# Squares for the norms moved from GpSimd to ScalarE and VectorE, and the addition of beta to VectorE, in an attention and feed-forward layer on eight cores

## Chip, cores and metric

One Trainium2 chip, all 8 cores, each with two of the 16 sequences. The metric is the device time in microseconds of the slowest core.

## What is computed

```python
x = x + attn(layernorm(x))          # 16 x 2048 x 1024, f32
x = x + ffn(layernorm(x))
# attn(x, Wq, Wk, Wv, Wo, gamma, beta), 16 heads of 64
q, k, v = (einsum('bsd,hde->bhse', x, W) for W in (Wq, Wk, Wv))
scores = where(causal, einsum('bhse,bhte->bhst', q, k) / sqrt(64), -inf)
out = einsum('bhst,bhte->bhse', softmax(scores), v)
y = x + heads(out) @ Wo
return (y - mean(y)) * rsqrt(var(y) + 1e-3) * gamma + beta
# ffn(x): weights are integers times 1/127, hidden size 3072
return (silu(x @ wg.T) * (x @ wu.T)) @ wd.T
```

In both lines the x under the function is layer-normed with eps 1e-5.

## The kernel before

Each core takes its 4096 tokens in 8 chunks of 512 (four 128-token tiles each; chunks 0 to 3 are the first sequence). The first half of the program is attention, stage g for chunk g. A stage is a row of steps: 8 pairs of heads times 4, 8, 12 or 16 key tiles (`ntiles`, L76). Two steps are a duo. For each duo TensorE makes the scores of two steps (L482), ScalarE their exponentials with a bias for each pair of heads (L882), VectorE multiplies the causal mask onto the tiles of the diagonal (L760), and TensorE takes the values (L502) and the sums (L515) of the duo before. At the end of a pair VectorE copies the values out of PSUM (`an`, L745), at the end of a stage ScalarE makes the reciprocals of the sums (L866, L870).

Between scores and values of a duo stand portions of other work, the groups of the list `FILL` (L30): q and k projections (eight of each per chunk), v projections, t (transposing the normed tokens), b (spreading the reciprocals, 4 short matmuls), w (the output projection of the chunk before), nq and nk (column sums of the squares of q and k) and s. Groups q0 to q3 and k0 to k3 belong to the next chunk, q4 to q7 and k4 to k7 to the stage's own. `portions` (L134) spreads them over the duos in proportion to width. All groups alternate between two PSUM banks: group f waits until group f - 2 is emptied (`emptied`, L388). Which engine empties is fixed by `on_act` (L169): ScalarE empties q, k and v ahead of stage 0 and in stages 0, 1, 4 and 5, and v also in 2 and 6; otherwise VectorE does (L619, L621, L624). Every engine goes through the same list in the same order in its own queue: exponentials or masks of the duo first, then what belongs to the groups that ended in it (`after`).

The norms bound the scores, so that the exponentials have a bias. GpSimd squares each q and k group from its bf16 copy in SBUF into one of four slots of `sqb` (L935); four squares are one norm group for TensorE (L453), VectorE reduces the result (L651, L655), and s ends it. ScalarE's exponentials of a new half of the heads wait for the bias.

For each token tile of the chunk before, VectorE adds the residual to the w groups (L644), takes statistics (L577, L584), subtracts the mean and multiplies with gamma (`ln3_a`, L675), ScalarE makes the reciprocal root (L813, L815), and VectorE makes the new x from it and `xr` (`ln3_x`, L683). GpSimd has by then added beta to `xr` (L941; semaphore xb). Statistics and the second norm follow (`ln2_s`, `ln2_z`, L700), whose bf16 result goes through DRAM. The first norm of later chunks is `stats1` and `z_of` (L603).

GpSimd's queue also issues the DMAs of all weights, which cast them to bf16; those of the feed-forward half from stage 7 on, when the space is free. SyncE's queue moves tokens.

The second half, from 1086 us, is the feed-forward part: 24 hidden blocks of gate (L545) and up (L551) matmuls, Silu on ScalarE (L894), the product on VectorE (L786), then the down matmuls (L566, L800). The w and b groups and the norms of the last chunk are done during its first chunk by the lists `TAIL`, `TAIL_DVE` and `TAIL_ACT`.

SBUF: `sqb` has 4 KB a partition and `odd` (scratch for the sums, L749) 1 KB behind it; `inv` has the 1 KB ahead of `sqb`.

Of the kernel before, what the change touches and what calls it, by code (L numbers as in the profile page):

```python
# [8 lines left out]
F32 = mybir.dt.float32  # L9
# [11 lines left out]
NCH = 8  # L21
# [191 lines left out]
def build_program():  # L213
# [37 lines left out]
    z2b = at("z2b", [128, D], BF16, 200704)  # L251
    pb = [at("pb%d" % i, [128, 2, 512], BF16, 202752 + 2048 * i) for i in range(NPB)]
    inv = at("inv", [128, 512], BF16, 210944)
    sqb = at("sqb", [128, 4, 512], BF16, 211968)

    odd = at("odd", [128, 256], F32, 216064)
    cb = at("cb_s", [128, 1384], BF16, 217088)
    cf = at("cf_s", [128, 138], F32, 219872)
    small = at("small", [128, 118], F32, 220448)
# [76 lines left out]
    with ExitStack() as stack:  # L336
# [42 lines left out]
                    g0.sem_clear(sem)  # L379
        block = ent(nc.Block())  # L380

        @block.tensor
        def _(pe):
            n = Tally()
# [26 lines left out]
            def fill(g, kind, i, lo, hi):  # L411
                if not here(g, kind, i):
                    return
                f = GROUP_NO[g, kind, i]
                if lo == 0 and f > 2:
                    emptied(f - 2)
                bank = fbank[f % 2]
                if kind in ("q", "k"):
                    w = wq if kind == "q" else wk
                    if lo == 0 and g <= 0 and chunk_of(g, kind, i) == 0:  # L420
                        pe.wait_ge(d_w[i + (8 if kind == "k" else 0)], 16)
                    if lo == 0 and (kind, i) == ("q", 0):
                        all_emptied(GROUP_NO[g, "t", 3])
                    project(lambda dc: w[:, i, dc, :], lambda dc: zt[:, dc, :], lo, hi, bank)
                elif kind == "v":
                    half, t = divmod(i, 4)
                    if lo == 0 and g <= 0 and chunk_of(g, kind, i) == 0:
                        for j in range(4):
                            pe.wait_ge(d_w[16 + 4 * half + j], 16)
                    project(lambda dc: zt[:, dc, 128 * t:128 * t + 128],  # L430
                            lambda dc: wv[:, half, dc, :], lo, hi, bank)
                elif kind == "w":
                    t, half = divmod(i, 2)
                    if lo == 0 and i == 0:
                        all_emptied(GROUP_NO[g, "b", 7])
                        if g == 1:
                            pe.wait_ge(S.d_wo, 128)
                    project(lambda p: an[:, aent(g - 1, p), 128 * t:128 * t + 128],
                            lambda p: wo[:, p, 512 * half:512 * half + 512], lo, hi, bank)
                elif kind == "b":  # L440
                    if i == 0:
                        pe.wait_ge(S.inv, g)
                        if g == 1:
                            pe.wait_ge(S.d_ce, 16)
                    for j in range(4):
                        r = slice(32 * j, 32 * j + 32)
                        last = pe.matmul(bank[r, :], esel(i)[:, r], inv[:], start=True, stop=True,
                                         tile_position=(0, 32 * j), skip_group_check=True)
                    last.then_inc(S.fmm, 1)
                elif kind in ("nq", "nk"):  # L450
                    pe.wait_ge(S.sq, 4 * norm_no(chunk_of(g, kind, i), kind, i) + 4)
                    for j in range(4):
                        last = pe.matmul(bank[32 * j:32 * j + 32, :], heads32, sqb[:, j, :], start=True,  # L453
                                         stop=True, tile_position=(0, 32 * j), skip_group_check=True)
                    last.then_inc(S.fmm, 1)
                elif kind == "s":
                    pe.wait_ge(S.vs, n("vs", 4 if chunk_of(g, kind, i) % 4 else 3))
                    pe.matmul(bank[:, 0:8], neg16, bexp[:, 8 * i:8 * i + 8], start=True,
                              stop=True).then_inc(S.fmm, 1)
                elif kind == "t":  # L460
                    if lo == 0:
                        pe.wait_ge(S.zd, 4 * (g + 1) + i + 1)
                    tb = bank[:].bitcast(BF16)
                    for dc in range(2 * lo, 2 * hi):
                        last = pe.transpose(tb[:, 128 * dc:128 * dc + 128],  # L465
                                            zb[:, i, 128 * dc:128 * dc + 128], ident)
                    if hi == 4:
                        last.then_inc(S.fmm, 1)
# [103 lines left out]
        def _(v):  # L572
# [39 lines left out]
            def evac(g, kind, i):  # L612
# [2 lines left out]
                c = chunk_of(g, kind, i)  # L615
                bank = fbank[f % 2]
                v.wait_ge(S.fmm, f)
                if kind == "q":
                    v.tensor_copy(qb[:, qent(c, i), :], bank[:]).then_inc(S.fed, 1)  # L619
                elif kind == "k":  # L620
                    v.tensor_copy(kb[:, kent(c // 4, c % 4, i), :], bank[:]).then_inc(S.fed, 1)  # L621
                elif kind == "v":
                    half, t = divmod(i, 4)
                    v.tensor_copy(vb[:, vent(c // 4, 4 * (c % 4) + t, half), :],  # L624
# [46 lines left out]
            def ln3_a(t):  # L671
                if t == 0:
                    v.wait_ge(S.d_gb, 32)
                v.wait_ge(S.st3, t + 1)
                v.scalar_tensor_tensor(yb[:], yb[:], mv3[t % 2][:, 0:1], gam[:], ALU.subtract,  # L675
                                       ALU.mult).then_inc(S.vx, 1)
                n("vx")
# [128 lines left out]
        def _(a):  # L806
# [23 lines left out]
            def evac(g, kind, i):  # L830
                f = GROUP_NO[g, kind, i]
                bank = fbank[f % 2]
                a.wait_ge(S.fmm, f)
                c = chunk_of(g, kind, i)
                if kind == "q":
                    out = qb[:, qent(c, i), :]
                elif kind == "k":
                    out = kb[:, kent(c // 4, c % 4, i), :]
                else:
                    half, t = divmod(i, 4)  # L840
                    out = vb[:, vent(c // 4, 4 * (c % 4) + t, half), :]
                a.activation(out, bank[:], ACT.Copy).then_inc(S.fea, 1)  # L842
# [61 lines left out]
        def _(g_):  # L904
# [15 lines left out]
            for i in range(8):  # L920
                g_.dma_start(wo[:, i, :], dwo[i, :, :]).then_inc(S.d_wo, 16)

            def after(g, kind, i):
                if here(g, kind, i) and kind in ("q", "k"):
                    j = seq_of(chunk_of(g, kind, i), kind, i)
                    if j >= 4:
                        g_.wait_ge(S.fmm, GROUP_NO[NORMS[j // 4 - 1][1]])
                    f = GROUP_NO[g, kind, i]
                    if on_act(g, kind):
                        g_.wait_ge(S.fea, EMPTIED[f][1])  # L930
                    else:
                        g_.wait_ge(S.fed, EMPTIED[f][0])
                    c = chunk_of(g, kind, i)
                    src = qb[:, qent(c, i), :] if kind == "q" else kb[:, kent(c // 4, c % 4, i), :]
                    g_.tensor_tensor(sqb[:, i % 4, :], src, src, ALU.mult).then_inc(S.sq, 1)  # L935
                if normed(g) and kind == "w" and i % 2:
                    t = 4 * (g - 1) + i // 2
                    if t == 0:
                        g_.wait_ge(S.d_gb, 32)
                    g_.wait_ge(S.fed, EMPTIED[GROUP_NO[g, kind, i]][0])  # L940
                    g_.tensor_tensor(xr[t % 3][:], xr[t % 3][:], bet[:], ALU.add).then_inc(S.xb, 1)  # L941

            def ffn_weight(b):

                if b < 48:
# [7 lines left out]
            for g in range(-1, NCH):  # L953
                if g == 7:
                    g_.wait_ge(S.fmm, GROUP_NO[6, "v", 3])
                    for b in range(12):
                        ffn_weight(b)
                for m in range(len(PORTIONS[g])):
                    for kind, i in ended(g, m):
                        after(g, kind, i)  # L960
                        if g == 7 and (kind, i) in FREES:
                            g_.wait_ge(S.fmm, GROUP_NO[g, kind, i])
                            for b in range(*FREES[kind, i]):
                                ffn_weight(b)
                    if g == 7 and m == 2 * ntiles(7):
                        g_.wait_ge(S.av, first_step(7) + 4 * ntiles(7))
                        for b in range(28, 46):
                            ffn_weight(b)
                    if g == 7 and m == 3 * ntiles(7):
                        g_.wait_ge(S.av, first_step(7) + 6 * ntiles(7))  # L970
                        for b in range(46, 51):
                            ffn_weight(b)
            g_.wait_ge(S.av, NSTEP)
            for b in range(51, 64):
                ffn_weight(b)
            for i in range(8):
                after(NCH, "w", i)
            g_.wait_ge(S.fmm, GROUP_NO[NCH, "w", 7])
            for b in range(64, 72):
                ffn_weight(b)  # L980
# [163 lines left out]
```

## Time and profile before

| | us |
|---|---|
| runs | 2102.86, 2106.58, 2150.33 |
| median | 2106.58 |
| profiled execution | 2103.54 |
| its span, slowest core | 2101.9 |
| spans of the eight cores | 2097.0 to 2101.9 |

The span goes from the first instruction to the last; the profiled execution's own time has 1.6 us more around it. The ends of the stages are read from L870, which runs once a chunk: 137.7, 250.8, 394.5, 571.5, 673.7, 788.5, 927.3 and 1086.0 us. Idle time of an engine matters only where another waits for it.

### The profile page before, as it was taken

The numbers are of one execution on the slowest core, as the hardware profiler recorded it, in microseconds if no ns is written. First come the engines' busy times: TensorE is split into PE (matmuls) and PEld (weight loads), VectorE is DVE, ScalarE is ACT, GpSimd is POOL, SyncE is SP. The second block draws the span as 40 slices with busy tenths as digits, with TensorE's granted clock in tenths as the row PEclk, the third lists the DMA queues.
The fourth block names the chain that finished last, engine by engine and source line by source line (L and its number), as shares of the span: only waits on it lengthen the run. The fifth ranks groups of instructions, "written<-read, shape, count | busy, mean of one in ns | idle before, by whom it ended". The sixth has DMA issues, their size and how long they took to land.

```text
span 2101.9 us, 47745 instructions; the slowest of 8 cores (2097.0 to 2101.9 us)
## 1 busy us (share of the span) xinstructions
PE 1923.7 (92%) x18592; PEld 837.3 (40%) x18592; DVE 828.3 (39%) x1393; ACT 838.4 (40%) x1177; POOL 283.4 (13%) x270
## 2 busy tenths in 40 slices
PE   4899888898887988888789999999999999999999
PEld 2444333333333433333234444444444444444444
DVE  3346647445567573643556312122121211212211
ACT  1466676786635757678763111010110101011010
POOL 5121213112122121321422000000000000000000
PEclk9999999999999999999899999999999999999999
DMA  9611202102103030152972520202002020110201
GB/s 195 116 32 48 87 22 72 62 12 69 65 22 117 27 112 12 52 120 44 165 157 73 119 70 6 95 1 68 33 27 74 6 95 1 56 45 6 85 1 51
DMA packets 61991, 132.47 MB, mean 63 GB/s; under 512 B 6864, under 2 KB 23504, under 8 KB 61776
## 3 DMA queue, kind: packets, MB, share of 16 engines
q1 hardware_dynamic: 46512, 101.80, 14.8%
q0 software_dynamic: 15264, 27.62, 8.6%
q8 instruction: 156, 2.56, 0.5%
q14 instruction: 59, 0.48, 0.1%
HBM read 115.07 MB, written 41.94 MB: 75 GB/s over the span
## 4 chain that ended last, share of the span: by engine, by line
PE 77%; issue 7%; ACT 7%; DVE 6%; DMA 2%; POOL 1%; ACTq 0%; DVEq 0%; SPq 0%; POOLq 0%
PE p L405 17%; PE s L545 16%; PE s L551 16%; PE p L566 16%; PE s L482 6%; ACT pb L882 5%; PE p L502 4%; PE p L515 2%; DVE small L577 1%; DMA wv_s<-wv 1%; DVE yb L644 1%; DVE pb L760 1%; DVE an L745 1%; DVE yb L675 1%; PE p L465 1%
## 5 line engine op out<-in xcount | busy, mean ns | idle before, releaser
L882 ACT ACTIVATE pb<-s,small 128x1024 bf16<-128x1024 f32 (+3 forms) x640 | 593.6, 985 | 208.4 <-PE s L482 206.8
L894 ACT ACTIVATE sg<-s 128x512 f32<-128x512 f32 x192 | 115.0, 599 | 832.2 <-PE s L545 832.1
L545 PE MATMUL s<-z2t,fw 128*128 128x512 bf16 x1536 | 364.5, 380 | 0.0
L551 PE MATMUL s<-z2t,fw 128*128 128x512 bf16 x1536 | 363.0, 379 | 0.0
L566 PE MATMUL p<-fw,hb 128*128 128x512 bf16 x1536 | 332.8, 379 | 0.0
L786 DVE TENSOR_TENSOR hb<-sg,s 128x512 bf16<-128x512 f32 x192 | 132.1, 688 | 495.2 <-PE s L551 475.8
L482 PE MATMUL s<-qb,kb 64*128 64x512 bf16 (+3 forms) x1280 | 199.1, 357 | 62.5 <-ACT pb L882 57.8
L545 PEld LDWEIGHTS s<-z2t,fw 128*128 128x128 bf16 x1536 | 150.0, 98 | 182.9 <-issue 4.3
L551 PEld LDWEIGHTS s<-z2t,fw 128*128 128x128 bf16 x1536 | 150.4, 98 | 181.6 <-issue 0.8
L566 PEld LDWEIGHTS p<-fw,hb 128*128 128x128 bf16 x1536 | 150.3, 98 | 181.2
L502 PE MATMUL p<-pb,vb 128*32 128x512 bf16 (+3 forms) x2560 | 180.6, 355 | 36.9 <-DVE pb L760 22.9
L800 DVE SCALAR_TENSOR_TENSOR xr<-p,xr 128x512 f32<-128x512 f32 x64 | 44.3, 692 | 271.2 <-PE p L566 271.2
L405 PE MATMUL p<-wv_s,zt 128*32 128x512 bf16 x2048 | 128.3, 384 | 19.3 <-ACT vb L842 9.3
L405 PE MATMUL p<-zt,wk_s 128*32 128x512 bf16 x2048 | 132.5, 393 | 10.8 <-DVE yb L644 3.6
L482 PEld LDWEIGHTS s<-qb,kb 64*128 64x128 bf16 x1280 | 54.8, 94 | 213.1 <-issue 209.9
L405 PE MATMUL p<-wo_s,an 128*32 128x512 bf16 x2048 | 130.2, 386 | 4.6 <-ACT qb L842 2.3
L405 PE MATMUL p<-zt,wq_s 128*32 128x512 bf16 x2048 | 132.1, 398 | 2.4 <-DVE yb L644 1.5
L515 PE MATMUL p<-pb,cb_s 128*32 128x512 bf16 (+3 forms) x1280 | 120.4, 354 | 8.1 <-ACT inv L870 8.1
L941 POOL TENSOR_TENSOR xr<-xr,bet 128x1024 f32<-128x1024 f32 x32 | 75.5, 2360 | 349.1 <-DVE yb L644 349.1
L502 PEld LDWEIGHTS p<-pb,vb 128*32 128x32 bf16 x2560 | 71.1, 97 | 114.8 <-issue 60.7
L935 POOL TENSOR_TENSOR sqb<-qb 128x512 bf16<-128x512 bf16 x64 | 81.0, 1278 | 252.7 <-ACT qb L842 131.1
L935 POOL TENSOR_TENSOR sqb<-kb 128x512 bf16<-128x512 bf16 x64 | 69.8, 1093 | 207.3 <-DVE kb L621 90.7
(64 smaller groups left out, 1224.0 us busy)
## 6 DMA issues: line engine op xcount, KB each, us to landing
xr<-x SPq DMA_DIRECT2D x67, 512.0 KB, 3.8
x<-xr SPq DMA_DIRECT2D x32, 512.0 KB, 2.8
o<-xr SPq DMA_DIRECT2D x32, 512.0 KB, 2.7
xin<-x SPq DMA_DIRECT2D x29, 512.0 KB, 3.8
z<-z2b SPq DMA_DIRECT2D x32, 256.0 KB, 2.2
zi<-z SPq DMA_DIRECT2D x128, 64.0 KB, 3.1
fw<-wg POOLq DMA_DIRECT2D x24, 256.0 KB, 13.5
fw<-wu POOLq DMA_DIRECT2D x24, 256.0 KB, 16.4
```

Of the source, the lines that this page charges most:

```text
L405: last = pe.matmul(bank[r, :], w_of(dc)[:, r], rhs_of(dc), start=(dc == 0), stop=(dc == 7), tile_position=(0, 32 * j), skip_group_check=True)
L482: last = pe.matmul(spair[step % 2][:, h, 0:w], kb[r, ke, c:c + 128], qb[r, qe, off:off + w], start=True, stop=True, tile_position=(64 * h, ...
L502: pe.matmul(p4[r, off:off + w], vb[:, ve, hc:hc + 32], pb[t % NPB][:, j // 2, 0:w], start=(tau == 0), stop=end, tile_position=(0, 32 * j), ...
L515: last = pe.matmul(p5[32 * j:32 * j + 32, off:off + w], onesw(pr), pb[(t + k) % NPB][:, h, 0:w], start=(pr == 0 and tau == 0), stop=(pr == ...
L545: last = pe.matmul(gbank[hc % 2], wg[hc][:, 128 * dc:128 * dc + 128], z2t[c % 2][:, dc, :], start=(dc == 0), stop=(dc == 7))
L551: last = pe.matmul(ubank[hc % 2], wu[hc][:, 128 * dc:128 * dc + 128], z2t[c % 2][:, dc, :], start=(dc == 0), stop=(dc == 7))
L566: last = pe.matmul(dbank[j % 2][:], hb[hc][:, 128 * t:128 * t + 128], wd[hc][:, 512 * half:512 * half + 512], start=(hc == 0), stop=(hc == ...
L786: v.tensor_tensor(hb[hc][:], sg[hc % 2][:], ubank[hc % 2], ALU.mult).then_inc(S.hm, 1)
L882: a.activation(pb[step % NPB][:, :, 0:w], spair[step % 2][:, :, 0:w], ACT.Exp, bias=bias[g % 2][:, pr:pr + 1], scale=0.125).then_inc(S.ex, 1)
L894: a.activation(sg[hc % 2][:], gbank[hc % 2], ACT.Silu, scale=1.0 / 127.0).then_inc(S.silu, 1)
L935: g_.tensor_tensor(sqb[:, i % 4, :], src, src, ALU.mult).then_inc(S.sq, 1)
L941: g_.tensor_tensor(xr[t % 3][:], xr[t % 3][:], bet[:], ALU.add).then_inc(S.xb, 1)
```

## The change

ScalarE, where it evicts q or k, first writes the square of the bank into `sqb` and then makes the copy. VectorE, where it evicts, makes the copy and then squares the copy in SBUF. `sqb` has five slots in place of four, used round robin, and `odd` moves to the address of `inv`. Beta is added by VectorE at the head of `ln3_a`, in all 32 token tiles. GpSimd keeps only its DMAs.

```diff
-    sqb = at("sqb", [128, 4, 512], BF16, 211968)
-    odd = at("odd", [128, 256], F32, 216064)
+    sqb = at("sqb", [128, 5, 512], BF16, 211968)
+    odd = at("odd", [128, 256], F32, 210944)
...
+        def squares_free(eng, c, kind, i):
+            j = seq_of(c, kind, i)
+            if j >= 5:
+                eng.wait_ge(S.fmm, GROUP_NO[NORMS[(j - 5) // 4][1]])
...
-                    pe.wait_ge(S.sq, 4 * norm_no(chunk_of(g, kind, i), kind, i) + 4)
+                    first = 4 * norm_no(chunk_of(g, kind, i), kind, i)
+                    pe.wait_ge(S.sq, first + 4)
...
# VectorE, evac
-                if kind == "q":
-                    v.tensor_copy(qb[:, qent(c, i), :], bank[:]).then_inc(S.fed, 1)
-                elif kind == "k":
-                    v.tensor_copy(kb[:, kent(c // 4, c % 4, i), :], bank[:]).then_inc(S.fed, 1)
+                if kind in ("q", "k"):
+                    dst = qb[:, qent(c, i), :] if kind == "q" else kb[:, kent(c // 4, c % 4, i), :]
+                    v.tensor_copy(dst, bank[:]).then_inc(S.fed, 1)
+                    squares_free(v, c, kind, i)
+                    v.wait_ge(S.fed, EMPTIED[f][0])
+                    v.tensor_tensor(sqb[:, seq_of(c, kind, i) % 5, :], dst, dst, ALU.mult).then_inc(S.sq, 1)
...
# VectorE, ln3_a
+                v.tensor_tensor(xr[t % 3][:], xr[t % 3][:], bet[:], ALU.add).then_inc(S.xb, 1)
                 v.wait_ge(S.st3, t + 1)
...
# ScalarE, evac
+                if kind in ("q", "k"):
+                    squares_free(a, c, kind, i)
+                    a.activation(sqb[:, seq_of(c, kind, i) % 5, :], bank[:], ACT.Square).then_inc(S.sq, 1)
...
# GpSimd
-            def after(g, kind, i):
...
-                    g_.tensor_tensor(sqb[:, i % 4, :], src, src, ALU.mult).then_inc(S.sq, 1)
...
-                    g_.tensor_tensor(xr[t % 3][:], xr[t % 3][:], bet[:], ALU.add).then_inc(S.xb, 1)
...
-                        after(g, kind, i)
...
-            for i in range(8):
-                after(NCH, "w", i)
```

## Rows read from the trace of the kernel before

**Rows 1.** The page: busy us (share) and instructions of each engine; granted TensorE clock
```profile
PE 1923.7 (92%) x18592; PEld 837.3 (40%) x18592; DVE 828.3 (39%) x1393; ACT 838.4 (40%) x1177; POOL 283.4 (13%) x270
...
PEclk9999999999999999999899999999999999999999
```

**Rows 2.** Busy time by stage: stretch, length, then each engine's busy us
```profile
137.70:250.80 113.10, 99.87 (x1592) 43.05 (x1588) 74.00 (x131) 75.53 (x113) 25.53 (x19) 0.98 0.21 67
...
394.50:571.50 177.00, 153.95 (x2212) 60.80 (x2212) 88.09 (x159) 132.52 (x159) 34.21 (x23) 0.97 0.13 44
571.50:673.70 102.20, 82.33 (x1332) 37.39 (x1332) 70.23 (x125) 41.72 (x78) 25.59 (x18) 0.95 0.23 74
673.70:788.50 114.80, 99.92 (x1592) 43.02 (x1588) 75.01 (x131) 75.41 (x113) 25.92 (x19) 0.99 0.20 66
...
1086.00:1229.00 143.00, 141.01 (x863) 62.48 (x861) 61.70 (x88) 32.74 (x52) 17.40 (x20) 1.00 0.47 111
```

**Rows 3.** The page: the chain that ended last, by engine
```profile
PE 77%; issue 7%; ACT 7%; DVE 6%; DMA 2%; POOL 1%; ACTq 0%; DVEq 0%; SPq 0%; POOLq 0%
```

**Rows 4.** Groups by form: busy us, mean ns of one, idle before and releasers
```profile
L760 DVE TENSOR_TENSOR pb<-pb,cb_s 128x256 bf16<-128x256 bf16 x256 | 84.8, 366 | 32.0 <-ACT pb L882 30.6 <-DVE p L751 0.2
L935 POOL TENSOR_TENSOR sqb<-qb 128x512 bf16<-128x512 bf16 x64 | 81.0, 1278 | 252.7 <-ACT qb L842 131.1 <-DVE qb L619 117.4 <-PE p L405 4.2
L941 POOL TENSOR_TENSOR xr<-xr,bet 128x1024 f32<-128x1024 f32 x32 | 75.5, 2360 | 349.1 <-DVE yb L644 349.1
...
L935 POOL TENSOR_TENSOR sqb<-kb 128x512 bf16<-128x512 bf16 x64 | 69.8, 1093 | 207.3 <-DVE kb L621 90.7 <-ACT kb L842 58.0 <-PE p L453 47.4
...
L675 DVE SCALAR_TENSOR_TENSOR yb<-yb,small,gam 128x1024 f32<-128x1024 f32 x32 | 46.7, 1458 | 0.4
...
L700 DVE TENSOR_SCALAR z2b<-xr,small 128x1024 bf16<-128x1024 f32 x32 | 37.4, 1168 | 3.1 <-ACT small L815 2.8 <-issue 0.3
...
L603 DVE TENSOR_SCALAR zb<-xin,small 128x1024 bf16<-128x1024 f32 x29 | 31.7, 1093 | 26.6 <-ACT small L815 26.4
```

**Rows 5.** The chain in order of time, 72 to 84 us: start, us, what
```profile
72.43 1.05 POOL sqb L935
```

**Rows 6.** Eight source lines one by one: ns minimum/median/maximum, first and last start
```profile
L603 DVE TENSOR_SCALAR zb<-xin,small x29: 794/814/1989, 13.7 to 822.5; 128x1024 bf16<-128x1024 f32 x29
...
L700 DVE TENSOR_SCALAR z2b<-xr,small x32: 796/812/2391, 202.6 to 1170.2; 128x1024 bf16<-128x1024 f32 x32
...
L760 DVE TENSOR_TENSOR pb<-pb,cb_s x256: 266/285/1629, 62.8 to 1081.5; 128x256 bf16<-128x256 bf16 x128
...
L675 DVE SCALAR_TENSOR_TENSOR yb<-yb,small,gam x32: 1260/1274/2382, 189.2 to 1154.1; 128x1024 f32<-128x1024 f32 x32
...
L683 DVE SCALAR_TENSOR_TENSOR xr<-yb,small,xr x32: 1272/1277/1543, 192.8 to 1160.6; 128x1024 f32<-128x1024 f32 x32
...
L634 DVE TENSOR_TENSOR an<-an,p x64: 650/681/689, 146.0 to 1099.2; 128x512 bf16<-128x512 bf16 x64
...
L621 DVE CAST kb<-p x28: 666/692/692, 266.9 to 972.2; 128x512 bf16<-128x512 f32 x28
...
L842 ACT ACTIVATE kb<-p x36: 597/598/609, 34.9 to 762.8; 128x512 bf16<-128x512 f32 x36
```

**Rows 7.** Timeline from 615 us: start, us, engine, line, what, idle before
```profile
615.24 2.36 POOL L941 TENSOR_TENSOR xr<-xr,bet 128x1024 f32<-128x1024 f32 x1 [25.16 <-DVE yb L644]
...
616.31 2.38 DVE L675 SCALAR_TENSOR_TENSOR yb<-yb,small,gam 128x1024 f32<-128x1024 f32 x1
```

**Rows 8.** The chain in order of time: first and last piece with L675
```profile
219.22 1.19 DVE yb L675
...
1074.17 2.38 DVE yb L675
```

**Rows 9.** Timeline from 584 us: a k group behind ScalarE's eviction
```profile
585.49 0.40 PE L405 MATMUL p<-zt,wk_s 128*32 128x512 bf16 x4 [0.63 <-ACT kb L842]
```

**Rows 10.** Groups by form: ScalarE's table loads
```profile
L894 ACT ACT_TABLE_LOAD x6 | 7.7, 1283 | 3.2 <-PE s L545 3.2
```

More of the change, by code:

```diff
@@ L450, in fill @@
                 elif kind in ("nq", "nk"):
-                    pe.wait_ge(S.sq, 4 * norm_no(chunk_of(g, kind, i), kind, i) + 4)
+                    first = 4 * norm_no(chunk_of(g, kind, i), kind, i)
+                    pe.wait_ge(S.sq, first + 4)
                     for j in range(4):
-                        last = pe.matmul(bank[32 * j:32 * j + 32, :], heads32, sqb[:, j, :], start=True,
+                        last = pe.matmul(bank[32 * j:32 * j + 32, :], heads32, sqb[:, (first + j) % 5, :], start=True,
                                          stop=True, tile_position=(0, 32 * j), skip_group_check=True)
@@ L921, in _ @@
                 g_.dma_start(wo[:, i, :], dwo[i, :, :]).then_inc(S.d_wo, 16)
-            def after(g, kind, i):
[L924 to L934, printed above, removed]
-                    g_.tensor_tensor(sqb[:, i % 4, :], src, src, ALU.mult).then_inc(S.sq, 1)
[L936 to L940, printed above, removed]
-                    g_.tensor_tensor(xr[t % 3][:], xr[t % 3][:], bet[:], ALU.add).then_inc(S.xb, 1)
             def ffn_weight(b):
```

## The prediction

> **What bounds the kernel now.** I read the page first, then the busy time stage by stage, the chain of work that ended last, the groups of instructions by form, and last the timeline around single instructions. The page gives a span of 2101.9 us with TensorE busy for 92% of it and VectorE and ScalarE at 39% and 40% [rows 1]. The average hides two different halves. The feed-forward half (from 1086 us) is TensorE alone: in its first stage TensorE works 141.0 of 143.0 us [rows 2], although the last layer-norm work and the b and w groups of the attention half lie in it. The attention half is where TensorE stands still: 13 us in stage 1 (137.7 to 250.8), 23 in stage 3, 20 in stage 4 [rows 2]. There no engine is the bound. TensorE, ScalarE (exponentials and evictions) and VectorE (evictions, causal mask, three layer norms) hand work to each other, and whoever is late for a moment stops TensorE. In stage 4 VectorE is busy for 70.2 of 102.2 us, in stage 3 ScalarE for 132.5 of 177.0 [rows 2]. In the chain TensorE has 77%, "issue" 7%, ScalarE 7%, VectorE 6% [rows 3], so some 126 us of the whole run are VectorE work with nothing beside it and 147 us ScalarE's. GpSimd has 1% of it. What the change gives or costs must come through those 6% and 7%, in the first 1086 us.
>
> **What GpSimd costs now.** Its 128 squares take 151 us and its 32 additions 75.5 us [rows 4], and almost nobody waits for a result: two squares of 1.05 us each stand in the chain in the first chunk (the first of them: [rows 5]). The cost is on VectorE. Five kinds of VectorE instructions have a mean well above their median [rows 4, 6]: 29 x (1.093 - 0.814) = 8.1 us for zb (L603), 32 x (1.168 - 0.812) = 11.4 for z2b (L700), 32 x (1.458 - 1.274) = 5.9 for L675, 256 x (0.366 - 0.285) = 20.7 for the mask (L760), and under 1 us for L683: 47 us together. The timeline shows why: the GpSimd addition runs from 615.24 for 2.36 us, VectorE's L675 begins at 616.31 and takes 2.38 us instead of 1.27, that is to 1.1 us after the addition's end [rows 7]. Going through the 64 instructions that are over 0.06 us too long, 63 have a GpSimd instruction beside them. Operations that read or write PSUM (L634, L842 and the like) never stretch: their minimum and maximum lie within 6% [rows 6]. The Trainium skill (SBUF — State Buffer, section "SBUF: two separate sides") calls this a lock: one of VectorE and GpSimd takes the shared pair of ports for its whole instruction, and the other stands still. The trace agrees for L675.
>
> **The change part by part**, against the profiled execution's own 2103.5 us (span 2101.9 and 1.6 around it); it lies 3 us under the median of the runs, 2106.6.
>
> *VectorE freed.* All 47 us go if GpSimd computes nothing. What counts is what lies on the path: of the 64 stretched instructions, 24 have more than 0.1 us of themselves in the chain, and their excess sums to 20 us. The stages with the most are 3 and 4. The other 27 us lie under TensorE's own work. I take 15 us, with 10 and 20 as bounds, because some of those 24 would leave a wait for another engine behind. Value: -15.
>
> *GpSimd's latency gone.* The two squares in the chain [rows 5] are 2.1 us. Value: -2.
>
> *Beta on VectorE.* 32 additions of 128x1024 f32 with both inputs in SBUF. The nearest row is L683, which reads the same two shapes plus a scalar: 1.277 us [rows 6]. The upper neighbour is GpSimd's own 2.36 us, the lower L634's 0.68 us for half the elements. I take 1.28: 41 us of VectorE. The new instruction stands directly ahead of L675 in the queue, so it delays the path where L675 is on it: 11 pieces of the chain, together 12.2 us (the first, and the last one, which was stretched to 2.38 [rows 8]). The four of the last chunk lie in the first feed-forward stage, where VectorE works 61.7 of 143.0 us [rows 2]; per three hidden blocks TensorE takes some 14 us there and VectorE some 11, so nothing is late. Bounds: 0 (it fills idle time while L675 waits for statistics) and 28 x 1.28 = 36. Value: +12. Where the GpSimd addition was itself waited for, the new one replaces it at 1.28 for 2.36; I leave that out. An addition that goes and a stretched instruction that shrinks are about the same size: 2.38 becomes 1.28 + 1.27.
>
> *Squares on VectorE.* In stages 2, 3, 6 and 7 VectorE evicts q and k: 56 groups, each now with a 128x512 bf16 square from SBUF behind it. The trace has no such form. L760 does 256 elements a partition in 0.285 us, L634 does 512 with one input in PSUM in 0.681 [rows 6]; twice L760 is 0.57, less the part that doesn't grow with size, so I take 0.45, with the copy's end waited for first. 56 x 0.45 = 25 us. The copy signals before the square, so the bank isn't held. In these four stages the chain has some 13% on VectorE (79 of 618 us, summed from its pieces); queued work weighs more where VectorE is already late, so I take a fifth of the 25 us: +5, bounds 0 and 25. The work gained in stage 3 is 4 x 1.28 + 16 x 0.45 = 12.3 us against 5.5 us of stretching lost, so VectorE gets busier there; in stages 1, 4 and 5 it gets freer (additions 5.1 us, stretching 8.5, 7.6 and 9.7).
>
> *Squares on ScalarE.* 72 groups (8 before the first chunk, 16 each in stages 0, 1, 4, 5), and here the square comes before the copy, from PSUM. Its row is L842, same shape and source, 0.598 us [rows 6]; neighbours on that queue overlap by some 0.1, so each copy comes 0.5 us later, 36 us in all. This is where I looked closest. The two banks alternate, and in the first half of a stage k groups alternate with short b groups, so one k group waits for the eviction of the k group before it: in stage 4 TensorE stops 0.63 us for every single one [rows 9]. There the whole 0.5 us goes on the path. Ten q or k evictions of ScalarE are in the chain, five of them in stage 4 between 573 and 589 us: +5. Bounds: 0 and 64 x 0.5 = 32 (the eight of the beginning lie largely under the loading of the weights). In stages 1 and 5 values, sums and scores stand between such groups and cover the delay; if that cover is gone, the exponentials behind it on ScalarE's queue are late too. The Trainium skill (ScalarE: Activation LUTs, section "Rules for kernel authors") would give multiplications to VectorE rather than ScalarE. Out of PSUM the trace does not bear it out: 0.598 us on ScalarE, 0.692 for the same eviction on VectorE [rows 6].
>
> *The rest.* The wait for a free slot of the five: q and k squares come four at a time, the one that reuses a slot needs a norm that TensorE has issued one group before, so it costs nothing. `odd` now shares an address with `inv`; `inv` has long been read when `odd` is written. GpSimd's queue loses its 160 operations and their waits, so the feed-forward weights can be issued a little earlier; they wait for TensorE anyway and no wait for weights is in the chain after 100 us. Value: 0.
>
> Sum: -15 - 2 + 12 + 5 + 5 = +5, so 2103.5 + 5 = 2108.5 us. About what the stretching gave is spent again on the two engines that now do the work.
>
> **The rivals.** *A, the freed VectorE outweighs the work.* All 20 us come back, the additions sit in VectorE's idle time while it waits for TensorE (half of them, +6), the squares cost 2 and 3: 2103.5 - 20 - 2 + 6 + 5 = 2092.5. For it: the stretches strike the mask, for which TensorE waits at once. Against: L675 is in the chain eleven times, and the addition stands in front of it. *B, ScalarE's evictions decide.* What stage 4 shows happens in every stage where ScalarE evicts: all 64 copies hold their bank 0.5 us longer, 32 us instead of 5: 2108.5 + 27 = 2135.5. It decides where TensorE has less than about 1.9 us (one group) of other work between two groups of one bank. Against it: in stages 1 and 5 TensorE has only 13 and 15 us of idle time in all and ScalarE 38 and 39 us [rows 2]. *C, the stretching stays.* GpSimd would hold VectorE by issuing DMAs as well; then 15 us don't come back: 2123.5. Against: 63 of 64 stretches have a GpSimd computation beside them. *D, the square needs another function table.* Then each square brings two loads of 1.283 us [rows 10] between exponentials: 64 x 2 x 1.283 = 164 us, of which ScalarE's idle time covers little: about 2255. The copies of today need none, and the six loads of Silu's line [rows 10] and the six others stand at the switch between exponentials and Silu. The Trainium skill (ScalarE: Activation LUTs, section "Table sets: the hidden batching unit") says that cheap functions are in every set, naming copy and a few others; that speaks against D if the square is one of them.
>
> **How the numbers follow.** Forecast 0.50, A 0.27, B 0.15, C 0.05, D 0.03. The forecast's own range, by the bounds of its terms, is 2096 to 2122. Taking in A and B to their middle: 2088 to 2134. Two per cent of the time before is 42 us (about what a measurement can tell): faster than 2064 needs more than all the stretching, 0.03; slower than 2149 needs D or B together with the upper bound for beta, 0.05; within, 0.92. The predicted time is 2108.5 us.
>
> **What would show it.** In the profile after, L603, L700, L675, L683 and L760 have means within 0.03 us of their medians; if not, C. An addition takes 1.2 to 1.3 us and a VectorE square 0.35 to 0.55. In stage 4 the waits of TensorE for a k eviction grow from 0.63 to 1.1 us and stages 0 and 4 get no shorter or a little longer; if stages 1 and 5 get longer as well, B. Stages 1 and 5 should shrink by 1 to 4 us, stages 2, 3, 6 and 7 grow by 0 to 4 each. The feed-forward half keeps its length within 1 us. Table loads beyond the twelve of today mean D. The sum is wrong if the attention half moves by more than 15 us either way.

## The result and the profile after

The changed kernel takes 2110.9 us (median of 11 runs) against 2104.4 us for the one before (11 runs): a ratio of 1.0025 with a 95% interval of 1.0015 to 1.0035, which is 5.3 us slower. The medians lie 6.6 us apart, so the slowdown is 5 to 7 us. This ratio and every one below count only the fast runs, as in the others the cores of a die show a lower granted clock and the time is some per cent longer. The forecast was 5 us slower. The total came out; how it comes about did not, as the experiments show: each of the terms was too small, and they cancelled.

The page of the profiled execution (2109.9 us; the slowest core has a span of 2108.4 us):

```profile
span 2108.4 us, 47639 instructions; the slowest of 8 cores (2100.0 to 2108.4 us)
...
PE 1924.4 (91%) x18592; PEld 839.5 (40%) x18592; DVE 840.2 (40%) x1481; ACT 869.7 (41%) x1249; POOL 57.3 (3%) x110
...
PEclk9999999999999999999999999999999999999999
...
PE 75%; ACT 8%; issue 7%; DVE 7%; DMA 2%; POOL 0%; ACTq 0%; DVEq 0%; SPq 0%; POOLq 0%
```

Against [rows 1, 3], VectorE is busy 12 us more (840.2 for 828.3) and ScalarE 31 us more, and in the chain TensorE has lost two points, which ScalarE and VectorE have taken. The groups by form show each kind of operation that was added, and four of the five that were stretched before:

```profile
L770 DVE TENSOR_TENSOR pb<-pb,cb_s 128x256 bf16<-128x256 bf16 x256 | 64.2, 285 | 33.0 <-ACT pb L895 31.5 <-DVE p L761 0.2
...
L847 ACT ACTIVATE sqb<-p 128x512 bf16<-128x512 f32 x72 | 43.1, 599 | 32.5 <-PE p L411 32.1
...
L685 DVE SCALAR_TENSOR_TENSOR yb<-yb,small,gam 128x1024 f32<-128x1024 f32 x32 | 40.9, 1278 | 0.0
...
L683 DVE TENSOR_TENSOR xr<-xr,bet 128x1024 f32<-128x1024 f32 x32 | 38.6, 1207 | 0.2 <-issue 0.2
...
L710 DVE TENSOR_SCALAR z2b<-xr,small 128x1024 bf16<-128x1024 f32 x32 | 25.8, 807 | 2.8 <-ACT small L825 2.8
...
L610 DVE TENSOR_SCALAR zb<-xin,small 128x1024 bf16<-128x1024 f32 x29 | 23.5, 811 | 32.3 <-ACT small L825 32.2
...
L630 DVE TENSOR_TENSOR sqb<-qb 128x512 bf16<-128x512 bf16 x28 | 11.9, 425 | 2.9
```

The mask has a mean of 285 ns (366 in [rows 4]), z2b 807 (1168), zb 811 (1093) and L685, which is L675 of before, 1.28 us. The stretching is gone: no z2b, L685 or masked tile takes more than 4% over its median (mask 294 ns at most, for 285). An addition of beta costs 1.207 us (1.28 was taken), a VectorE square 0.425 (0.45 was taken), a ScalarE square 0.599, as its neighbour L842 in [rows 6]. Where the 5 us sit shows by stage, with the start of the reciprocal's exponential (L870 before, L883 after) as the stage's end on each core, median of the eight cores, in us:

| stage | 0 | 1 | 2 | 3 | 4 | 5 | 6 | 7 | feed-forward |
|---|---|---|---|---|---|---|---|---|---|
| before | 137.8 | 113.2 | 143.8 | 177.0 | 102.2 | 113.1 | 140.1 | 155.9 | 1015.4 |
| after | 138.7 | 114.2 | 143.7 | 177.4 | 101.9 | 115.0 | 140.4 | 157.4 | 1015.2 |

Stages 1 and 5 grew by 1.0 and 1.9 us, although VectorE is busy less there. These two, with 3 and 4 between them, in the view by stretches (start and end, length, then busy us of TensorE, its weight loads, VectorE, ScalarE and GpSimd, the granted clock, the DMA share and GB/s):

```profile
138.00:252.10 114.10, 99.87 (x1612) 43.74 (x1608) 69.71 (x135) 82.00 (x128) 0.00 (x0) 1.00 0.20 67
392.60:569.90 177.30, 155.77 (x2196) 61.00 (x2192) 93.74 (x176) 133.16 (x158) 0.00 (x0) 0.96 0.14 46
569.90:671.80 101.90, 78.64 (x1284) 35.90 (x1280) 66.30 (x127) 46.89 (x92) 0.00 (x0) 0.95 0.20 66
671.80:786.40 114.60, 101.36 (x1620) 44.35 (x1612) 69.07 (x131) 82.04 (x127) 0.00 (x0) 0.99 0.19 64
```

In stage 1 VectorE has gone from 74.0 to 69.7 us and ScalarE from 75.5 to 82.0 [rows 2]. VectorE's relief did not pay there; ScalarE's extra work cost more. The view of waits says what it cost. First before, then after (who waited for whom, us in total, times, longest):

```profile
POOL sqb L935 <- PE p L453: 47.4, 9, 12.2
...
PE p L502 <- DVE pb L760: 22.9, 19, 4.6
...
PE p L502 <- DVE an L745: 13.6, 12, 3.2
...
PE p L405 <- ACT kb L842: 3.8, 6, 1.3
PE p L405 <- ACT qb L842: 3.3, 4, 1.0
```

```profile
PE s L489 <- ACT pb L895: 60.9, 130, 2.4
...
PE p L509 <- DVE pb L770: 16.9, 18, 3.3
...
PE p L509 <- DVE an L755: 13.4, 13, 2.3
PE p L411 <- ACT kb L855: 12.4, 17, 1.8
...
PE p L411 <- ACT qb L855: 7.1, 6, 1.7
```

TensorE's waits for the mask fell by 6 us, those for ScalarE's q and k evictions rose from 7.1 to 19.5 us and from 10 to 23 cases. Of the 12.4 us more, 4.5 lie in stage 4 (5.1 to 9.6), 2.4 in stage 1 (0.7 to 3.1) and 2.7 in stage 5 (0.7 to 3.4). The reader can see a single one in the timeline of stage 4, the place of [rows 9]: square, then copy, then TensorE 1.18 us late instead of 0.63.

```profile
590.44 0.60 ACT L847 ACTIVATE sqb<-p 128x512 bf16<-128x512 f32 x1 [2.22 <-PE p L411]
...
590.93 0.59 ACT L855 ACTIVATE kb<-p 128x512 bf16<-128x512 f32 x1
...
591.67 0.40 PE L411 MATMUL p<-zt,wk_s 128*32 128x512 bf16 x4 [1.18 <-ACT kb L855]
```

### The profile page after: what moved, and what is told of

The parts are those of the page before. It is cut to its first block, busy times and chain, and to the rows that moved or that the text cites. A ratio compares the mean times of both kernels' runs of the same rounds, so it can differ in the third digit from the quotient of the medians.

```text
span 2108.4 us, 47639 instructions; the slowest of 8 cores (2100.0 to 2108.4 us)
## 1 busy us (share of the span) xinstructions
PE 1924.4 (91%) x18592; PEld 839.5 (40%) x18592; DVE 840.2 (40%) x1481; ACT 869.7 (41%) x1249; POOL 57.3 (3%) x110
## 3 DMA queue, kind: packets, MB, share of 16 engines
q1 hardware_dynamic: 46512, 101.80, 14.5%
## 4 chain that ended last, share of the span: by engine, by line
PE 75%; ACT 8%; issue 7%; DVE 7%; DMA 2%; POOL 0%; ACTq 0%; DVEq 0%; SPq 0%; POOLq 0%
PE p L411 16%; PE p L573 16%; PE s L552 16%; PE s L558 16%; ACT pb L895 6%; PE s L489 5%; PE p L509 4%; PE p L522 2%; DVE small L584 2%; DMA wv_s<-wv 1%; DVE yb L653 1%; DVE an L755 1%; ACT sqb L847 1%; PE p L472 1%; ACT vb L855 0%
## 5 line engine op out<-in xcount | busy, mean ns | idle before, releaser
L489 PE MATMUL s<-qb,kb 64*128 64x512 bf16 (+3 forms) x1280 | 198.2, 355 | 66.7 <-ACT pb L895 60.9
L411 PEld LDWEIGHTS p<-wv_s,zt 128*32 128x32 bf16 x2048 | 50.8, 98 | 82.2 <-issue 47.4
L411 PEld LDWEIGHTS p<-zt,wk_s 128*32 128x32 bf16 x2048 | 50.7, 97 | 81.4 <-issue 46.0
L770 DVE TENSOR_TENSOR pb<-pb,cb_s 128x256 bf16<-128x256 bf16 x256 | 64.2, 285 | 33.0 <-ACT pb L895 31.5
```

The costliest lines, as they stand in the source:

```text
L411: last = pe.matmul(bank[r, :], w_of(dc)[:, r], rhs_of(dc), start=(dc == 0), stop=(dc == 7), tile_position=(0, 32 * j), skip_group_check=True)
L489: last = pe.matmul(spair[step % 2][:, h, 0:w], kb[r, ke, c:c + 128], qb[r, qe, off:off + w], start=True, stop=True, tile_position=(64 * h, ...
L770: v.tensor_tensor(p, p, mask.unsqueeze(1).broadcast_to([128, 2, 128]), ALU.mult).then_inc(S.mk, 1)
```

## The experiments

All ratios are to the kernel before, run beside each experiment. The experiments are of three kinds: what GpSimd cost in all, single parts of the change made alone, and single parts taken out of the changed kernel, where GpSimd computes nothing. A microsecond figure behind a ratio is the ratio's distance from 1 times 2104 us; a difference of two experiments is the difference of their ratios.

A second measure stands beside the ratio where it matters: the mean span of those cores that were granted a clock of 0.98 or more, against the same mean of the kernel before, run beside it (2098.9 to 2099.3 us). It is called the undisturbed mean. It is needed because a pair of cores at a lower clock, which the last section describes, lengthened 8 of the 9 executions of e6 that its ratio counts, but also 7 of the 24 of the kernel before that e5 to e8 are measured against.

| | e1 | e2 | e3 | e4 | e5 | e6 | e7 | e8 | e9 | e10 | e11 |
|---|---|---|---|---|---|---|---|---|---|---|---|
| undisturbed mean, us | 2067.4 | 2091.5 | 2102.5 | 2096.0 | 2093.0 | 2095.2 | 2096.1 | 2091.0 | 2086.3 | 2095.3 | 2090.9 |
| against before | -31.5 | -7.4 | +3.6 | -2.9 | -6.0 | -3.8 | -2.9 | -8.0 | -13.0 | -4.0 | -8.4 |

For the changed kernel it is 2103.0 us, some 4 us over before.

**e1, nobody does the work.**

```diff
-                a.activation(sqb[...], bank[:], ACT.Square).then_inc(S.sq, 1)
-                    v.tensor_tensor(sqb[...], dst, dst, ALU.mult).then_inc(S.sq, 1)
-                v.tensor_tensor(xr[t % 3][:], xr[t % 3][:], bet[:], ALU.add).then_inc(S.xb, 1)
-                v.wait_ge(S.xb, t + 1)
+            v.memset(sqb[:], 0.0).then_inc(S.sq, 1)     # once, at the start
```

> Leaves out the squares (the slots are zeroed once and the norms read zeros, so every bias is zero) and the addition of beta; the rest is the changed kernel. It measures what GpSimd's computing costs the kernel before in all. Theory F (the sum as forecast: stretching 15 us and latency 2 us on the path, paid back by beta 12, VectorE squares 5, ScalarE squares 5): 17 us faster than before, 2086. Rival R (the stretching is mostly off the path, the banks that ScalarE holds longer are nearly the whole cost): 6 to 9 us faster, 2096.

Measured: 2074.1 us, ratio 0.9858 (0.9844 to 0.9872), 29.9 us faster. Both theories had too little, F by 13 us. TensorE had waited for a GpSimd square for only 2.8 us in all before, so the 30 us came for the most part by way of VectorE. The waits of TensorE:

```profile
PE s L489 <- ACT pb L888: 60.4, 134, 2.4
...
PE p L509 <- DVE pb L766: 8.4, 13, 2.2
...
PE p L509 <- DVE an L751: 5.9, 10, 1.2
...
PE p L411 <- ACT kb L848: 4.9, 7, 1.3
```

Behind the mask TensorE waits 8.4 us for 22.9, behind the copy of the values (`an`) 5.9 for 13.6. That copy never stretched itself (665 to 693 ns in all 64 cases before), so it was late because of something ahead of it in VectorE's queue. The forecast's count took the chain's pieces with a stretched instruction in them, 20 us, and then 15. It left out delays that came to light one or two instructions later, as with this copy. All of VectorE's pieces of the chain sum to 137 us before and to 103 in e1, GpSimd's to 15.5 and 6.3; the stretched instructions alone did not tell which of them would go.

**e2 to e4, one part alone.** GpSimd keeps the other parts, in its function `after`. All three have the change's five slots, which turned out to matter (e5).

```diff
# e2: of the change only
+                v.tensor_tensor(xr[t % 3][:], xr[t % 3][:], bet[:], ALU.add).then_inc(S.xb, 1)
# e3: of the change only
+                    a.activation(sqb[...], bank[:], ACT.Square).then_inc(S.sq, 1)
# e4: of the change only
+                    v.tensor_tensor(sqb[...], dst, dst, ALU.mult).then_inc(S.sq, 1)
```

> Only beta moves to VectorE; all 128 squares stay on GpSimd. Theory F: +12 for the additions, -7 for the half of the stretching that GpSimd's additions cause: 5 us slower than before, 2109. Rival R: VectorE's additions lie in its idle time, the mask is stretched less: 0 to 4 us faster, 2101.

Measured: 2098.1 us, 0.9984 (0.9962 to 1.0005), 3.4 us faster and not clear of noise.

> Only the 72 squares of the groups that ScalarE evicts move, ahead of its copy; beta and the other 56 squares stay on GpSimd. Theory F: +5 for the longer held banks, -2 for the latency, -4 for stretching gone: within 1 us of before, 2103. Rival R: the waits of TensorE for ScalarE's q and k evictions grow by 12 us and carry through: 7 to 10 us slower, 2112.

Measured: 2109.5 us, 1.0021 (1.0011 to 1.0031), 4.4 us slower.

> Only the 56 squares of the groups that VectorE evicts move; beta and the other 72 squares stay on GpSimd. Theory F: +5 for the squares, -3 for stretching gone: 2 us slower than before, 2106. Rival R: 0 to 3 us faster, 2102.

Measured: 2101.6 us, 0.9987 (0.9977 to 0.9996), 2.7 us faster.

Only ScalarE's squares lose. Rival R is borne out for e2 and e4 and in direction for e3; F had e3 at no change and the other two slower. Stage by stage there was a surprise in e4: stages 1, 4 and 5 were 0.7, 1.9 and 0.6 us shorter, and in these VectorE makes no squares.

**e5, five slots and nothing else.**

```diff
-    sqb = at("sqb", [128, 4, 512], BF16, 211968)
-    odd = at("odd", [128, 256], F32, 216064)
+    sqb = at("sqb", [128, 5, 512], BF16, 211968)
+    odd = at("odd", [128, 256], F32, 210944)
-                    if j >= 4:
-                        g_.wait_ge(S.fmm, GROUP_NO[NORMS[j // 4 - 1][1]])
+                    squares_free(g_, c, kind, i)
```

> The kernel before with five slots for the squares in place of four (and odd at inv's address); GpSimd still computes everything. e4 shortened stages 1, 4 and 5 by 0.6 to 1.9 us although it puts no square on VectorE there. Theory G (the fifth slot lets GpSimd's squares start earlier, which moves what they collide with): 2 to 4 us faster than before, 2101, with stages 1, 4 and 5 as in e4. Rival: the slots change nothing, 2104, and e4's gain is VectorE's own.

Measured: 2099.8 us for 2106.0 us, 0.9981 (0.9961 to 1.0002). The medians lie 6 us apart, the ratio says 4, and its interval just takes in no change. The undisturbed mean is 6.0 us shorter, over 90 and 176 spans that scatter by 2 to 3 us, so there is a gain, of 4 to 6 us. Stages 2, 4 and 6 are 2.1, 1.4 and 2.7 us shorter, stage 1 is not. What GpSimd waited for before its squares:

```profile
POOL sqb L939 <- ACT qb L848: 132.6, 23, 22.8
...
POOL sqb L939 <- DVE kb L627: 104.4, 28, 8.2
...
PE p L509 <- DVE pb L766: 21.1, 20, 4.2
```

Before the change GpSimd stood in front of a taken slot for 47.4 us in nine waits ("POOL sqb L935 <- PE p L453" above, the longest of the nine 12.2 us). With a fifth slot that row is gone. Its other waits before squares grew, so that all of them together fell by 34 us, from 460 to 426. Behind the blocked square in GpSimd's queue stood later squares, so the slot also set what they would collide with. That the collisions moved is argued, not shown; the stretching as a whole is hardly less (the mask's mean is 364 ns).

Against e5 as the base the parts add up. Beta alone (e2) is 0.9984 to 0.9981, VectorE's squares (e4) 0.9987, ScalarE's (e3) 1.0021: 0.6, 1.3 and 8.4 us, 10.3 together. The whole change is 1.0025, 9.3 us over e5. So the 5 us are -4 for the fifth slot, near 0 for beta (an addition against a stretch, as forecast), +1 for VectorE's squares and +8 for ScalarE's. With intervals of 2 to 4 us to either side, only the last is clear of zero. The undisturbed means say the same: -6.0 for the slot, -1.4 for beta, +3.1 and +9.6 for the squares, 11 together, and 10 for the whole change over e5.

**e6, ScalarE's squares back on GpSimd.**

```diff
# changed kernel
-                    a.activation(sqb[...], bank[:], ACT.Square).then_inc(S.sq, 1)
# GpSimd, for the groups that ScalarE evicts
+                    g_.wait_ge(S.fea, EMPTIED[f][1])
+                    g_.tensor_tensor(sqb[...], src, src, ALU.mult).then_inc(S.sq, 1)
```

> The changed kernel, but the 72 squares of ScalarE's groups stay on GpSimd; beta and the other 56 squares are VectorE's. Theory H (ScalarE's squares ahead of the copy are the one part that loses): 8 to 10 us faster than before, 2095, faster than both kernels. Rival (the parts share one saving, the stretching, so that it can't be had twice): as e2, 2098 to 2103.

Measured: 2112.9 us, 1.0028 (1.0001 to 1.0056), 12 runs. In the profiled execution cores 0, 1, 4 and 5 have spans of 2090.7 to 2098.9 us; the other four, on both dies, 2106.8 to 2113.2, with a stage 5 of 123.1 us where the first four have 111.6. There the granted clock was down (below), as it was for some pair of cores in all but one of the counted executions. What the edit itself is worth is read from the cores that were spared: the one execution without such a pair took 2102.0 us, and the undisturbed mean is 3.8 us under before. Theory H had 8 to 10 us and fails; the rival, 2098 to 2103, fits. The cause it gives, one saving that can't be had twice, isn't needed, as e5 with the prices of beta (-1.4) and of VectorE's squares (+3.1) gives -4.3. On the undisturbed cores stages 1, 2 and 5 are 1.6, 3.0 and 1.5 us shorter than before, and stage 7 is 2.5 us longer.

**e7, ScalarE copies first.** All the work of the change stays; only the order of two instructions and the source of one change.

```diff
                 a.activation(out, bank[:], ACT.Copy).then_inc(S.fea, 1)
+                if kind in ("q", "k"):
+                    squares_free(a, c, kind, i)
+                    a.wait_ge(S.fea, EMPTIED[f][1])
+                    a.activation(sqb[...], out, ACT.Square).then_inc(S.sq, 1)
```

> The changed kernel with ScalarE's copy first and its square after it, from the copy in SBUF. Theory H by way of the bank (the bank held 0.5 us longer is the price): the waits of TensorE for q and k evictions of ScalarE fall from 19.5 us back to about 8, and the run is 5 to 10 us faster than the changed kernel, 2098 to 2104. Rival (ScalarE's time itself is the price, since the exponentials behind come late all the same): the eviction waits fall, those for the exponentials grow, 2110.

Measured: 2101.5 us, 0.9975 (0.9959 to 0.9992): 10.5 us faster than the changed kernel and 5 us faster than the one before. By the undisturbed means it is 7 and 3 us. Against the changed kernel stages 4, 0, 5 and 1 are 3.3, 2.0, 1.7 and 1.1 us shorter, stage 7 is 2.6 us longer. The same place in the timeline, with the square (0.63 us from SBUF) after the copy and TensorE back at 0.63 us:

```profile
579.63 0.60 ACT L852 ACTIVATE kb<-p 128x512 bf16<-128x512 f32 x1 [1.44 <-PE p L411]
...
580.32 0.63 ACT L856 ACTIVATE sqb<-kb 128x512 bf16<-128x512 bf16 x1
...
580.37 0.40 PE L411 MATMUL p<-zt,wk_s 128*32 128x512 bf16 x4 [0.63 <-ACT kb L852]
```

```profile
PE s L489 <- ACT pb L896: 59.3, 126, 2.4
...
PE p L411 <- ACT kb L852: 3.8, 6, 1.0
PE p L411 <- ACT qb L852: 3.7, 4, 1.4
```

The waits shown are those of core 0, whose clock was down for part of the attention half. On core 2 of the same execution, whose clock wasn't, the waits for q and k evictions are 10.0 us and those for the exponentials 61.2. So the first fell from 19.5 to 8 or 10 us (7.1 before the change), and the second did not grow (60.9). The bank was the larger part of the price. ScalarE's time is not free: e8, below, is faster than e7 by another 4 us by the ratios and 5 by the undisturbed means.

**e8 to e10, one part left out of the changed kernel.** In e8 and e10 the slots are zeroed once at the start, and TensorE waits for the squares that are still made.

```diff
# e8: the changed kernel without
-                    a.activation(sqb[...], bank[:], ACT.Square).then_inc(S.sq, 1)
# e9: without, and without the wait for it in ln3_x
-                v.tensor_tensor(xr[t % 3][:], xr[t % 3][:], bet[:], ALU.add).then_inc(S.xb, 1)
# e10: without
-                    v.tensor_tensor(sqb[...], dst, dst, ALU.mult).then_inc(S.sq, 1)
```

> The changed kernel, leaving out the 72 squares of ScalarE's groups (their norms read what the slots hold). It gives the price of ScalarE's squares with GpSimd idle. Theory H: e1's 2074 and the changed kernel's 2110 lie 36 us apart; ScalarE's squares are some 12 of it, so 2098. Theory F, the term as forecast: 5 us, 2105.

Measured: 2095.1 us, 0.9956 (0.9939 to 0.9972). ScalarE's squares cost 0.0069 of 2104, 14.5 us (12.0 by the undisturbed means), of which e7 gives back 10.5 (6.9). That is theory H's 12 and not F's 5. The stages that get shorter most are 5, 1 and 4 (3.9, 3.5 and 3.0 us); 6 and 0 follow with 2.0 and 1.4, and stage 7 gets 1.6 us longer.

> The changed kernel, leaving out the addition of beta. It gives the price of beta on VectorE with GpSimd idle. Theory H (the changed kernel lies 36 us over e1, ScalarE's squares were 15 of it): beta 12 to 14, so 2097, mostly from stages 2, 3 and 7. Theory F's term is 12 as well. Rival (the additions lie in idle time, as e2 seemed to say): 3 to 5, 2106.

Measured: 2090.1 us, 0.9939 (0.9926 to 0.9952). Beta costs 0.0086, 18 us (16.7 by the undisturbed means), the dearest of the three and more than any of the expectations; 5.4 us in stage 2, 4.0 in stage 3, 3.2 in stage 7. TensorE waits less for what VectorE does behind it:

```profile
PE p L509 <- DVE pb L768: 14.7, 17, 2.2
...
PE p L509 <- DVE an L753: 7.1, 10, 1.3
```

> The changed kernel, leaving out the 56 squares of VectorE's groups (their norms read what the slots hold). Theory H: the remaining 7 to 9 of the 36 us, so 2102, from stages 2, 3, 6 and 7 alone. Theory F's term is 5, 2105.

Measured: 2101.0 us, 0.9981 (0.9971 to 0.9991). VectorE's squares cost 0.0044, 9 us (7.7 by the undisturbed means), as theory H had it, from stages 2, 3 and 6 (4.9, 3.1 and 3.2 us). Stage 7 did not shrink (0.9 us longer), and stage 4, without such squares, is 1.9 us longer.

The three prices are 42 us together, and leaving out all three (e1) gives 35. Each price is uncertain by 3 to 4 us, and by the undisturbed means it is 36.4 against 35.6, so it isn't shown that the parts cost more one by one than together.

**e11, beta split by stage.** Squares on GpSimd with five slots; beta on VectorE, save in stages 3 and 7.

```diff
+def beta_on_pool(t):
+    return t // 4 + 1 in (3, 7)
...
+                if not beta_on_pool(t):
+                    v.tensor_tensor(xr[t % 3][:], xr[t % 3][:], bet[:], ALU.add).then_inc(S.xb, 1)
```

> All squares on GpSimd with five slots (e5), beta on VectorE except for the eight tiles of stages 3 and 7, where GpSimd keeps it. e2 was shorter than before in stages 1, 2, 4, 5 and 6 and 3 us longer in stage 7. Theory (the stages add up): 136.8 + 111.4 + 141.6 + 177.3 + 99.8 + 111.2 + 138.0 + 155.0 + 1015 = 2086 for the span, some 2090 with the slowest core, 14 us faster than before and faster than both kernels. Rival (what a stage saves by being early is lost at the next, or the clock falls as in e6): 2098 or more.

Measured: 2097.4 us, 0.9968 (0.9956 to 0.9980), 6.7 us faster than the kernel before and 12 us faster than the changed one. It beats both, but the stages did not add up: stage 4 is 101.8 us where e2 had 99.8, and stage 7 is 156.4 where e5 had 155.0. The gain is half of what the sum promised.

## Why the prediction was right in total and wrong in its terms

*The total.* Forecast 5 us slower, measured 5.3 (ratio 1.0025). That it came out so closely is luck: 17 us of gain were forecast and 30 measured, 22 us of cost and 35, so the two errors of 13 us cancel. None of the rivals came true as a whole. The range of 2096 to 2122 is narrower than the bounds of the terms: added up, they give 2081.5 to 2184.5.

*VectorE freed, -15, and latency, -2.* The terms were mis-sized by almost half: 30 us (e1). The mechanism is as told: every stretch vanished with GpSimd's computing. The step that failed is taking the path's share from the stretched instructions that are in the chain themselves ("24 have more than 0.1 us of themselves in the chain"): a delay is passed down the queue, and the chain can show another instruction at its end. That 20 us was named as upper bound was wrong for the same reason. For the latency the forecast saw two squares of GpSimd in the chain. The chain of before also runs through three of its additions, 7.1 us together:

```profile
215.70 2.38 POOL xr L941
...
615.25 2.37 POOL xr L941
...
753.39 2.38 POOL xr L941
```

Beside each of them runs a stretched VectorE instruction (z2b in 1.64 and 1.99 us, L675 in 2.38), and no instruction is shown waiting for their result. So they belong to the stretching, and the count of stretched instructions in the chain passes them over.

*Beta, +12.* The price of one (1.28, measured 1.21) and its place were right: the chain of the changed kernel has eleven pieces of the addition, together 10.1 us. One of them, in stage 1:

```profile
238.25 1.22 DVE xr L683
```

Its cost with GpSimd idle was 18 us (e9), half as much again as forecast. The waits for the mask and for the an copy are 8.5 us longer with it, so what stands behind it in the queue is late as well. The sentence that an addition and the stretch it replaces are about the same size is borne out by e2 against e5.

*VectorE's squares, +5.* Measured 9 us (e10), from 0.425 us each. The taken share of a fifth should have been two fifths of 24 us.

*ScalarE's squares, +5.* Measured 14.5 us (e8); the chain of the changed kernel has 29 pieces of the square, 14.0 us together. One place was right: the k groups of stage 4, where the wait grew from 0.63 to 1.18 us as forecast (1.1). What failed is "in stages 1 and 5 values, sums and scores stand between such groups and cover the delay". They do so only in part: those two stages bear 7.4 of the 14.5 us (e8). The forecast's own sign for rival B, stages 1 and 5 longer as well, came. Rival B had this mechanism with 32 us; it is at work there, at about half that price. That stages 1 and 5 would shrink by 1 to 4 us was wrong for the same reason. Stages 2, 3, 6 and 7 moved by -0.1 to +1.5 us, at the low end of what was forecast.

*No cost for the fifth slot.* No wait for it shows in the changed kernel, but having it with GpSimd at work takes away the 47 us in front of a taken slot, and e5 gains 4 to 6 us by it. The forecast counted the new slot's wait and not the old one's.

*Rivals C and D.* All stretching went, so not C. The table loads are the same twelve, so not D: a square on ScalarE needs no other table than the exponentials. The Trainium skill (ScalarE: Activation LUTs, section "Table sets: the hidden batching unit") has cheap functions in every set, and the square behaves like one.

## What to carry to other kernels

Work that is added to an evicting engine goes after the instruction that frees the bank, even where it then reads a slower source: here 0.63 us after the copy cost a quarter (by the undisturbed means two fifths) of what 0.60 us before it did. An engine that is off the critical path can still be dear through a second one that it blocks; to know how dear, leave its work out once, since the stretched instructions in the chain came to 20 us and the forecast's two terms to 17 where 30 were to be had. And when a part is moved, change the buffers alone first: here that alone gave 4 to 6 us, which the moved parts then spent twice over.

## What the hardware showed that was not expected

In some executions of five kernels the granted clock fell on a pair of cores and stayed down for a stage: in 7 of 24 counted executions of the kernel before (those beside e5 to e8), 8 of 9 of e6, 3 of 12 of e5, 2 of 11 of e2 and 1 of 12 of e7. Such a core has a mean clock of 0.96 to 0.98 and a span mostly 9 to 22 us over the undisturbed mean. In e6 core 2 and core 4 of the same execution, from 620 us (stretch, length, busy us of TensorE, weight loads, VectorE, ScalarE, GpSimd, granted clock, DMA share, GB/s), first core 2:

```profile
620.00:630.00 10.00, 7.90 (x130) 3.41 (x132) 9.59 (x17) 5.24 (x11) 2.49 (x2) 1.00 0.14 57
630.00:640.00 10.00, 6.02 (x97) 2.79 (x92) 9.13 (x18) 2.55 (x8) 2.49 (x2) 0.89 0.58 183
640.00:650.00 10.00, 9.74 (x156) 4.39 (x152) 8.57 (x16) 5.25 (x11) 3.08 (x3) 0.87 0.37 134
...
700.00:730.00 30.00, 28.75 (x390) 12.25 (x382) 13.54 (x29) 18.17 (x22) 0.26 (x1) 0.81 0.06 19
```

```profile
620.00:630.00 10.00, 9.04 (x160) 4.20 (x160) 9.68 (x15) 4.69 (x11) 4.97 (x3) 1.00 0.33 116
630.00:640.00 10.00, 6.02 (x76) 2.15 (x72) 9.25 (x17) 3.97 (x9) 0.00 (x0) 0.83 0.46 150
640.00:650.00 10.00, 10.00 (x184) 4.45 (x176) 9.16 (x17) 5.34 (x12) 3.25 (x3) 1.00 0.28 91
...
700.00:730.00 30.00, 28.02 (x466) 13.11 (x468) 19.51 (x33) 18.83 (x24) 2.10 (x2) 1.00 0.05 20
```

Both cores pause between 630 and 640 us, with TensorE busy for 6.0 of 10 us, as do the other six (5.9 or 6.0). Read by single microseconds, both show the same answer to the pause: the clock falls from 1.00 to 0.50 (from 2.4 to 1.2 GHz) and is back at 1.00, by 642 us on core 2 and by 640 on core 4. The 0.89 and 0.83 of the rows are means over these two levels.

What follows on core 2 is another thing. From 647 us its clock is 0.81 in every single microsecond, which is no mixture of the two levels, and stays there until 808 us, but for some 4 us around 800. A score matmul of 512 columns takes 432 ns there and 381 on core 4, and stage 5 takes 123.1 us for 111.6. In e7's profiled execution cores 0 and 1 were at 0.81 too (stage 5 of 122.5 us for 113.3). On core 0 that began at 613 us, ahead of its pause between 630 and 640 us, but behind an earlier one, with a clock of 0.50 until 603 us. In both cases 0.81 came 5 to 10 us after the clock was back at 1.00; yet cores 0, 1, 4 and 5 of e6 went through the same fall and return without it. It came to neighbouring cores together, by the mean clocks of the 21 executions counted above (0 and 1, 2 and 3, 4 and 5 or 6 and 7), in 19 of them while the other two cores of the die kept 0.98 or more. What decides, and why e6 had it in 8 of 9 executions, is open; it wasn't tried.
